# A decoder layer in one kernel on eight cores: the written-out order of its steps, laid out anew for another TensorE clock

## The chip, the cores and the metric

The kernel runs on all 8 cores of one Trainium2 chip, two dies of four cores each. Each core computes one of the 8 batch elements, with no exchange between cores. The metric is the device time of the slowest core in microseconds.

## The reference

One decoder layer with post-normalisation on x of 8 x 256 x 256, all in float32:

```python
x = layernorm(x + mamba2(x))             # two Mamba layers and a final layernorm
x = layernorm(x + xattn(x, ctx, mask))   # 16 heads of 16, keys and values from ctx
x = layernorm(x + ffn(x))                # 256 -> 1024 -> 256, quantised weights and tokens
# one Mamba layer, E = 512 channels, N = 16 states:
xc, z = split(layernorm(x) @ in_w.T)
xc = silu(conv4(xc) + cb);  dt, Bm, Cm = split(xc @ xp_w.T)
dt = softplus(dt @ dtp_w.T + dtp_b)
h_t = exp(dt_t * A) * h_(t-1) + dt_t * xc_t * B_t;   y_t = sum_n h_t * C_t
x = x + ((y + xc * D) * silu(z)) @ out_w.T
# ffn: tokens to 8 bits, weights to {-1, 0, 1}, a 3-tap convolution along the sequence, silu
```

## The kernel before, in words

The sequence is cut into two tiles of 128 positions. A visit is one Mamba layer on one tile, so there are four: v = 0 and 1 are layer 0 on tiles 0 and 1, v = 2 and 3 layer 1. Within a visit the scan over time is cut into 16 units s = 0 to 15. A unit holds two chunks of 128 channels and two states, each 128 positions long, so 128 x 512 elements. A step is written (v, s) below. For each unit:

- `unit_decay` (ScalarE, L1141): four exponentials exp(dt * A), into SBUF for even units and into PSUM for odd ones.
- `unit_input`: dt * xc * B. For even units TensorE makes it with the diagonals of B (L758, on tile 1 also L765 for the carry), into PSUM; for odd units GpSimd multiplies (L1660) rows of B that a DMA has spread over the partitions, and on tile 1 `add_carry` (L1672) adds the carry.
- `scan` (VectorE, L1305): the recurrence.
- `weigh`: state times C, by GpSimd (L1684) for 12 units and by VectorE (L1318) for units 9, 11, 13 and 15, into one of three buffers.
- `add_unit` (TensorE, L779): four transposing adds of the weighted states into y in PSUM.

Around the units stand, per visit: `statistics`, `root` (GpSimd), `normalise`, `turn_x`, `copy_hT`, `project_x`, `copy_x`, `convolve`, `silus`, `project_rows`, `copy_rows`, `turn_rows`, `project_dt`, `softplus` (L1107), `scale_x`, `b_diagonals`, `turn_dtx`, `copy_dtxT` for the inputs, `project_z` (L690), `copy_z` (L1327), `silu_z` (L1093) and `skip` for the gate's other factors. When all 16 units are added, `gate` (VectorE, L1334) multiplies by silu(z), and `turn_gated`, `copy_gated`, `project_out` (L807) and `add_out` (L1339) end the visit; `add_out` of one visit of layer 0 feeds the same tile's visit of layer 1. ScalarE loads a function table at three places in a visit (L1077, L1095, L1109).

Weight preparation for the feed-forward part (`sum_weights`, `mean_weights`, `quantise_weights(k, part)`, L1359 to L1365) and the keys and values lie in visit 0. Attention of tile 0 (`statistics_f`, `norm_f`, `root_f`, `norm_f_add`, `statistics_1`, `root_1`, `norm_1`, `turn_q` L842, `project_q` L853, then per group `scores`, `maximum`, `exps`, `turn_probs`, `copy_probs`, `weigh_values`) is woven into visit 3. Attention of tile 1 and the feed-forward part (`linear_1`, `middle_tap`, `outer_taps`, `silu_hidden`, `largest`, `linear_2` and others) follow the last gate.

What sets the order: one list, `ORDER`, of 711 steps (L83 on). Each engine's program walks the list and issues the steps that are its own, so the list gives four orders at once, one per engine; how steps of different engines stand to each other in it has no effect. Between engines only semaphores order the work; a step waits at its place, and what is behind it on its engine waits too. The waits that matter here, v being the visit and g = 16 v + s a unit's number: a scan needs its input and decay; an input for unit g and a decay wait until scan g - 4 is done (`scanned`); a weighing needs its scan and unit g - 3 added (`y_added`); GpSimd's first input of a visit needs the DMA of B's rows. SP's program (all DMAs) isn't in the list: it has its own order, and its DMAs for a visit wait for `copy_rows`. Some TensorE steps carry extra matmuls of zeros (`keep_clock`, `add_zeros`, L633 and L638), which travel with their step.

Of the kernel before, what the change touches and what calls it, by code (L numbers as in the profile page):

```python
# [98 lines left out]
    ("unit_input", 0, 6), ("weigh", 0, 2), ("softplus", 1), ("unit_input", 0, 8), ("quantise_weights", 0, 2),
    ("first_exponents", 1), ("project_z", 1), ("first_decays", 1), ("quantise_weights", 1, 2), ("unit_decay", 0, 6),  # L100
    ("carry_over", 1, 0), ("unit_input", 0, 9), ("unit_decay", 0, 7), ("scale_x", 1), ("add_unit", 0, 1),
    ("add_unit", 0, 2), ("unit_decay", 0, 8), ("weigh", 0, 3), ("scan", 0, 6), ("unit_decay", 0, 9), ("scan", 0, 7),
    ("weigh", 0, 4), ("add_unit", 0, 3), ("unit_decay", 0, 10), ("scan", 0, 8), ("weigh", 0, 5), ("add_unit", 0, 4),
    ("unit_decay", 0, 11), ("unit_input", 0, 10), ("scan", 0, 9), ("unit_input", 0, 11), ("unit_decay", 0, 12),
    ("unit_input", 0, 12), ("scan", 0, 10), ("unit_input", 0, 13), ("turn_dtx", 1), ("unit_decay", 0, 13),
    ("add_unit", 0, 5), ("scan", 0, 11), ("unit_decay", 0, 14), ("weigh", 0, 6), ("scan", 0, 12),
    ("unit_decay", 0, 15), ("weigh", 0, 7), ("add_unit", 0, 6), ("unit_input", 0, 14), ("copy_dtxT", 1),
    ("scan", 0, 13), ("weigh", 0, 8), ("unit_decay", 1, 0), ("unit_input", 1, 0), ("scan", 0, 14),
    ("unit_input", 0, 15), ("unit_decay", 1, 1), ("add_unit", 0, 7), ("weigh", 0, 9), ("add_unit", 0, 8),
    ("unit_decay", 1, 2), ("weigh", 0, 10), ("unit_input", 1, 2), ("weigh", 0, 11), ("add_unit", 0, 9),  # L110
    ("weigh", 0, 12), ("add_unit", 0, 10), ("scan", 0, 15), ("add_unit", 0, 11), ("weigh", 0, 13), ("weigh", 0, 14),
    ("unit_decay", 1, 3), ("add_unit", 0, 12), ("weigh", 0, 15), ("add_unit", 0, 13), ("unit_input", 1, 1),
    ("add_unit", 0, 14), ("copy_z", 1), ("add_unit", 0, 15), ("gate", 0), ("unit_input", 1, 3), ("scan", 1, 0),
    ("turn_gated", 0), ("skip", 1), ("copy_gated", 0), ("add_carry", 1, 1), ("add_carry", 1, 3), ("scan", 1, 1),
    ("carry_over", 1, 1), ("unit_decay", 1, 4), ("weigh", 1, 0), ("project_out", 0), ("scan", 1, 2),
    ("unit_decay", 1, 5), ("weigh", 1, 1), ("unit_decay", 1, 6), ("add_unit", 1, 0), ("add_out", 0), ("weigh", 1, 2),
    ("unit_input", 1, 4), ("statistics", 2), ("root", 2), ("unit_input", 1, 6), ("scan", 1, 3), ("unit_input", 1, 5),
# [1669 lines left out]
```

How the kernel before makes its waits and increments, by code:

```python
    def after(eng, semaphore, count):  # L494
        if count > 0:
            eng.wait_ge(semaphore, count)
# [63 lines left out]
        @block.sync  # L560
# [14 lines left out]
                sp.dma_start(w[k].rearrange("p (k h) -> p k h", k=(KD, KH)[k]),  # L575
                             d[half].rearrange("(k p) h -> p k h", p=P)).then_inc(ffn_loaded[k], 16)
            sp.dma_start(skip_diag[0][:, :, :], d["skip_diag"][0]).then_inc(skip_diag_loaded[0], 16)
            sp.dma_start(ctxT, d["ctxT"]).then_inc(ctx_wk_loaded, 16)
            for k, tile_of, loaded in ((1, wk, ctx_wk_loaded), (2, wv, wv_loaded)):
                sp.dma_start(tile_of, d["wa"][k].rearrange("(k p) c -> p k c", p=P)).then_inc(loaded, 16)
            sp.dma_start(mask.rearrange("p (t l) -> p t l", t=TILES),
                         d["mask"].rearrange("(t p) c -> p t c", p=P)).then_inc(mask_loaded, 16)
            for v in range(VISITS):
                sp.wait_ge(rows_ready, v + 1)
                sp.dma_start(d["bc_rows"][v], low_rows[XB:XR, :]).then_inc(rows_stored, 16)
                sp.wait_ge(rows_stored, 16 * v + 16)
                after(sp, own_input_ready, UNITS_N // 2 * (v - 1))
# [4 lines left out]
                if v == 1:  # L593
                    sp.wait_ge(v_ps_ready, 1)
                    sp.wait_ge(off_ready, 1)
# [14 lines left out]
                if v == 1:  # L611
                    sp.wait_ge(conv_ready, 2 * TILES)
                    sp.dma_start(conv_diag[:, :, :], d["tap_diag"]).then_inc(tap_diag_loaded, 16)
```

## Time and profile before

| | us |
|---|---|
| median of 3 runs | 230.63 (230.03 to 240.78) |
| the profiled execution | 229.31 |
| its span, first to last instruction, slowest core | 227.6 |
| spans of the other cores | 223.9 to 227.2 |
| granted TensorE clock, mean of a core | 0.977 to 0.992 |
| start of the four gates | 66.4, 99.3, 128.8, 164.8 |

Times in the rows are microseconds from the span's start. A row of a timeline gives start, length, engine, line, operation, output<-inputs, shapes and how many instructions follow each other; in brackets the idle time of the engine before it and what ended it. Engines: PE is TensorE (PEld its weight loads), DVE VectorE, ACT ScalarE, POOL GpSimd. A granted clock of 1.00 is 2.4 GHz, of 0.50 1.2 GHz.

### The profile page before, as it was taken

How to read it: one execution, taken by the hardware profiler on the slowest of the kernel's cores; microseconds unless marked ns; L12 is line 12 of the kernel's file. 1: busy time of each engine (PE TensorE's matmuls, PEld its weight loads, DVE VectorE, ACT ScalarE, POOL GpSimd, SP SyncE). 2: the span in 40 equal slices, each digit the busy share in tenths (PEclk: the TensorE clock that was granted, in tenths of full speed). 3: DMA queues.
4: the chain of work that ended last, by engine and by line, in shares of the span. 5: the costliest groups of instructions: out<-in, count | busy, mean ns of one | idle time of the engine just before them, and what ended most of it. 6: DMA issues, size and time to landing. Idle time of an engine off the chain costs nothing.

```text
span 227.6 us, 3860 instructions; the slowest of 8 cores (223.9 to 227.6 us)
## 1 busy us (share of the span) xinstructions
PE 193.9 (85%) x1294; PEld 144.8 (64%) x1294; DVE 170.1 (75%) x260; ACT 154.0 (68%) x451; POOL 128.7 (57%) x152
## 2 busy tenths in 40 slices
...
DMA packets 7463, 17.14 MB, mean 75 GB/s; under 512 B 866, under 2 KB 4850, under 8 KB 6804
## 3 DMA queue, kind: packets, MB, share of 16 engines
...
## 4 chain that ended last, share of the span: by engine, by line
PE 39%; ACT 28%; DVE 10%; POOL 10%; issue 7%; DMA 3%; POOLq 0%; DVEq 0%; ACTq 0%
ACT d_ps L1141 7%; ACT decay L1141 6%; POOL weighted L1684 6%; PE y_ps L779 4%; ACT c_rows L1187 4%; PE y_ps L633 4%; DMA b_rows<-bc_rows_dram 3%; DVE state L1305 3%; PE u_ps L758 2%; PE u_ps L633 2%; POOL u_sb L1660 2%; DVE state L1514 2%; PE y_ps L898 2%; ACT L1077 2%; PE bank L807 2%
## 5 line engine op out<-in xcount | busy, mean ns | idle before, releaser
L1684 POOL TENSOR_TENSOR weighted<-state,c_rows 128x512 f32<-128x512 f32 x48 | 61.8, 1303 | 7.0 <-PE y_ps L779 5.0
L1660 POOL TENSOR_TENSOR u_sb<-dtx,b_rows 128x512 f32<-128x512 f32 x32 | 43.5, 1366 | 25.4 <-DMA b_rows<-bc_rows_dram 19.6
L1141 ACT ACTIVATE decay<-dt,negA 128x127 f32<-128x127 f32 x128 | 40.6, 392 | 2.3 <-DVE state L1305 2.3
L1305 DVE TENSOR_TENSOR_SCAN state<-d_ps,u_sb 128x512 f32<-128x512 f32 x32 | 38.6, 1207 | 4.3 <-POOL u_sb L1672 3.1
L1305 DVE TENSOR_TENSOR_SCAN state<-decay,u_ps 128x512 f32<-128x512 f32 x32 | 38.5, 1205 | 3.9 <-PE u_ps L765 1.5
L1141 ACT ACTIVATE d_ps<-dt,negA 128x127 f32<-128x127 f32 x128 | 39.4, 357 | 2.7 <-DVE state L1305 2.7
L779 PE MATMUL y_ps<-ident,weighted 128*128 128x128 f32 x256 | 36.8, 281 | 3.4 <-POOL weighted L1684 2.7
L1698 POOL TENSOR_TENSOR ln_rstd<-ln_var,minus_half 128x1 f32<-128x1 f32 x8 | 4.8, 605 | 56.4 <-DVE ln_var L1382 56.4
L779 PEld LDWEIGHTS y_ps<-ident,weighted 128*128 128x128 f32 x256 | 29.9, 145 | 9.3 <-POOL weighted L1684 5.8
L758 PE MATMUL u_ps<-b_diag,dtxT 128*128 128x256 f32 x128 | 33.1, 386 | 2.6 <-DVE state L1305 1.8
L758 PEld LDWEIGHTS u_ps<-b_diag,dtxT 128*128 128x128 f32 x128 | 22.6, 190 | 6.7 <-DVE state L1305 2.2
L1318 DVE TENSOR_TENSOR weighted<-state,c_rows 128x512 f32<-128x512 f32 x16 | 16.9, 1054 | 4.6 <-PE y_ps L779 3.6
L633 PE MATMUL y_ps<-zero_b 128*128 128x512 bf16 x41 | 13.5, 442 | 4.4 <-POOLq L1613 4.4
L672 PE MATMUL bank<-conv_in,conv_diag 128*128 128x128 f32 x128 | 15.0, 275 | 0.3 <-ACT conv_in L1071 0.3
L672 PEld LDWEIGHTS bank<-conv_in,conv_diag 128*128 128x128 f32 x128 | 14.7, 192 | 0.5 <-issue 0.5
L633 PE MATMUL u_ps<-zero_b 128*128 128x512 bf16 x42 | 12.1, 408 | 0.4 <-DVE state L1514 0.4
L1187 ACT ACTIVATE c_rows<-bank,negmax 128x256 f32<-128x256 f32 x20 | 9.2, 475 | 4.2 <-DVE negmax L1428 4.1
L1277 DVE TENSOR_TENSOR b_diag<-ident,bank 128x1024 f32<-128x1024 f32 x4 | 4.8, 1209 | 8.6 <-PE bank L708 8.6
L633 PEld LDWEIGHTS y_ps<-zero_b 128*128 128x128 bf16 x41 | 4.2, 109 | 8.2 <-POOLq L1613 4.4
L658 PEld LDWEIGHTS bank<-hT,w_in 128*128 128x128 f32 x64 | 7.9, 195 | 1.4 <-issue 1.0
L1428 DVE TENSOR_REDUCE negmax<-bank 128x2 f32<-128x512 f32 x10 | 6.4, 677 | 3.0 <-PE bank L875 3.0
L658 PE MATMUL bank<-hT,w_in 128*128 128x128 f32 x64 | 8.2, 278 | 0.4 <-ACT hT L1064 0.4
...
## 6 DMA issues: line engine op xcount, KB each, us to landing
...
conv_diag<-in_ffn_diag SPq DMA_DIRECT2D x1, 768.0 KB, 11.5
...
```

What stands on the lines that cost most here:

```text
L633: pe.matmul(free[:, :], zero_b[:, :], four, start=True, stop=True)
L658: mm = pe.matmul(half_bank(half)[:, e % 2 * W:(e % 2 + 1) * W], w_in[layer(v)][:, k * E + e * P:k * E + (e + 1) * P], hT[:, k, :], start=( ...
L672: mm = pe.matmul(half_bank(half)[:, e % 2 * W:(e % 2 + 1) * W], conv_diag[:, e * CONV + c, :], conv_in[layer(v)][:, e, tile(v) * W + c:til ...
L758: mm = pe.matmul(u_ps[g % 2][:, e * 2 * W:(e + 1) * 2 * W], dtxT[v % 2][:, (chunk(s) + e) * P:(chunk(s) + e + 1) * P], b_diag[v % 2][:, 2 ...
L779: mm = pe.matmul(y_ps[v % 2][:, (chunk(s) + e) * P:(chunk(s) + e + 1) * P], weighted[g % RING][:, e, n, :], ident[:, :], start=False, stop ...
L1141: a = nc.scalar.activation((decay if on_pe(s) else d_ps)[g // 2 % DECAYS][:, e, n, 1:], dt[v % 2][:, chunk(s) + e, 1:], ACT.Exp, scale=neg ...
L1187: a = nc.scalar.activation(probs[i % AHEAD][:, h, :], pair_bank(t, u)[:, h * L:(h + 1) * L], ACT.Exp, bias=negmax[i % AHEAD][:, h:h + 1], ...
L1305: nc.vector.tensor_tensor_scan(state[:, slot(s), :, :].rearrange("p c l -> p (c l)"), (decay if on_pe(s) else d_ps)[g // 2 % DECAYS][:, :, ...
L1318: nc.vector.tensor_tensor(weighted[g % RING][:, :, :, :], state[:, slot(s), :, :].rearrange("p (e n) l -> p e n l", e=2), c_rows[v % 2][:, ...
L1428: nc.vector.tensor_reduce(negmax[i % AHEAD][:, :], pair_bank(t, u)[:, :].rearrange("p (h l) -> p h l", h=2), AX.X, ALU.max, negate=True).t ...
L1660: nc.gpsimd.tensor_tensor(u_sb[g % 2][:, :, :, :], dtx[v % 2][:, chunk(s):chunk(s) + 2, :].unsqueeze(2).to_broadcast([P, 2, 2, W]), b_rows ...
L1684: nc.gpsimd.tensor_tensor(weighted[g % RING][:, :, :, :], state[:, slot(s), :, :].rearrange("p (e n) l -> p e n l", e=2), c_rows[v % 2][:, ...
```

## The change

The list `ORDER` holds the same 711 steps in another order. No step, no wait, no buffer and nothing outside the list changes; SP's program is untouched. The new list was laid out for a TensorE clock of 0.96 to 1.0 of full speed. The moves that the prediction speaks of:

| engine | where | before | after |
|---|---|---|---|
| VectorE | visit 0 | scan (0,0), then mask, mean, quantise (0,0), (0,1), (1,0), scan (0,1) | mask, mean, quantise (0,0), (0,1), (0,2), (1,0), then scan (0,0), (0,1) |
| VectorE | visit 0 | `b_diagonals(1)`, quantise (0,2), (1,2), `scale_x(1)` before scan (0,6) | quantise (1,2) before scan (0,4); `scale_x(1)`, `b_diagonals(1)` before scan (0,11) |
| VectorE | gate 0 | scan (0,15), weigh 13, 15, `copy_z(1)`, gate, scan (1,0) | `copy_z(1)` behind scan (0,7); scan (0,15), (1,0), weigh 13, 15, gate |
| GpSimd | visit 0 | inputs 1, 3, 5, weigh 0, input 7, weigh 1, 2, `first_exponents(1)` | inputs 1, 3, `first_exponents(1)`, inputs 5, 7, weigh 0, 1 |
| TensorE | gate 0 | `turn_gated(0)`, `skip(1)`, `project_out(0)` | `skip(1)` behind `turn_dtx(1)`, long before |
| GpSimd | visit 1 | weigh (1,0), (1,1), (1,2), `root(2)`, input 5, 7 | input 5, 7, `root(2)`, then weigh (1,0) to (1,2) |
| ScalarE | visit 1 | `copy_hT(2)`, decays 7 to 12, `silus(2)`, softplus, decay 13 | `copy_hT(2)`, decays 8 to 11, `negative_A(1)`, `silus(2)`, softplus, decays 12, 13 |
| VectorE | visits 1, 2 | `copy_z(2)` before `add_out(1)` | `copy_z(2)` before `scale_x(2)` |
| TensorE | visit 2 | `project_z(3)` behind `project_rows(3)` | `project_z(3)` before `project_x(3)` |
| VectorE | visit 3 | scans 0 to 3, `add_out(2)`, norm chain, scan 4, `norm_1(0)`, scan 5 | scans 0, 1, `add_out(2)`, norm chain, `norm_1(0)`, scans 2 to 5, maxima 0, 1 |
| TensorE | gate 3 | `turn_gated(3)`, `scores(0,3)`, `project_out(3)`, `weigh_values(0,1)` | `weigh_values(0,1)` behind `add_unit(3,11)`, `scores(0,3)`, `turn_gated(3)`, `project_out(3)` |

Two stretches of the diff, the first visit's start and the start of visit 3:

```diff
@@ -82,127 +82,127 @@
...
-    ("project_dt", 0), ("b_diagonals", 0), ("project_z", 0), ("softplus", 0), ("scale_x", 0), ("sum_weights", 0),
-    ("turn_dtx", 0), ("copy_dtxT", 0), ("turn_x", 1), ("unit_input", 0, 0), ("sum_weights", 1), ("copy_hT", 1),
-    ("unit_decay", 0, 0), ("project_x", 1, 0), ("unit_decay", 0, 1), ("project_keys",), ("copy_z", 0),
-    ("unit_decay", 0, 2), ("scan", 0, 0), ("copy_x", 1, 0), ("project_x", 1, 1), ("copy_keys",), ("mask_off",),
-    ("mean_weights",), ("project_values",), ("quantise_weights", 0, 0), ("quantise_weights", 0, 1),
-    ("convolve", 1, 0), ("copy_values",), ("unit_input", 0, 1), ("copy_x", 1, 1), ("quantise_weights", 1, 0),
-    ("unit_decay", 0, 3), ("convolve", 1, 1), ("unit_input", 0, 3), ("unit_decay", 0, 4), ("scan", 0, 1),
-    ("unit_input", 0, 2), ("quantise_weights", 1, 1), ("unit_decay", 0, 5), ("unit_input", 0, 5),
-    ("unit_input", 0, 4), ("silus", 1), ("scan", 0, 2), ("skip", 0), ("scan", 0, 3), ("weigh", 0, 0),
...
-    ("offset_x", 0), ("unit_decay", 3, 0), ("unit_input", 3, 0), ("gate", 2), ("unit_input", 3, 1),
-    ("unit_decay", 3, 1), ("unit_input", 3, 2), ("scan", 3, 0), ("add_carry", 3, 1), ("unit_decay", 3, 2),
-    ("unit_input", 3, 3), ("turn_gated", 2), ("scan", 3, 1), ("copy_gated", 2), ("add_carry", 3, 3),
-    ("carry_over", 3, 1), ("unit_decay", 3, 3), ("scan", 3, 2), ("unit_input", 3, 5), ("project_out", 2),
-    ("unit_decay", 3, 4), ("scan", 3, 3), ("weigh", 3, 0), ("unit_decay", 3, 5), ("unit_input", 3, 4), ("add_out", 2),
-    ("weigh", 3, 1), ("statistics_f", 0), ("unit_decay", 3, 6), ("skip", 3), ("norm_f", 0), ("root_f", 0),
-    ("unit_decay", 3, 7), ("add_unit", 3, 0), ("add_unit", 3, 1), ("add_carry", 3, 5), ("norm_f_add", 0),
-    ("carry_over", 3, 2), ("unit_input", 3, 6), ("weigh", 3, 2), ("statistics_1", 0), ("scan", 3, 4), ("root_1", 0),
-    ("unit_input", 3, 7), ("norm_1", 0), ("unit_decay", 3, 8), ("unit_input", 3, 8), ("carry_over", 3, 3),
-    ("scan", 3, 5), ("turn_q", 0), ("add_carry", 3, 7), ("add_unit", 3, 2), ("weigh", 3, 3), ("copy_xqT", 0),
-    ("project_q", 0), ("scan", 3, 6), ("weigh", 3, 4), ("add_unit", 3, 3), ("scan", 3, 7), ("copy_q", 0),
...
+    ("turn_rows", 0), ("project_dt", 0), ("b_diagonals", 0), ("softplus", 0), ("scale_x", 0), ("turn_dtx", 0),
+    ("sum_weights", 0), ("unit_decay", 0, 0), ("copy_dtxT", 0), ("unit_decay", 0, 1), ("sum_weights", 1),
+    ("turn_x", 1), ("unit_input", 0, 0), ("unit_decay", 0, 2), ("project_z", 0), ("unit_decay", 0, 3), ("copy_z", 0),
+    ("copy_hT", 1), ("project_keys",), ("project_values",), ("copy_keys",), ("mask_off",), ("mean_weights",),
+    ("project_x", 1, 0), ("copy_values",), ("quantise_weights", 0, 0), ("project_x", 1, 1), ("copy_x", 1, 0),
+    ("convolve", 1, 0), ("quantise_weights", 0, 1), ("copy_x", 1, 1), ("silus", 1), ("quantise_weights", 0, 2),
+    ("convolve", 1, 1), ("quantise_weights", 1, 0), ("skip", 0), ("unit_input", 0, 1), ("scan", 0, 0),
+    ("project_rows", 1), ("unit_input", 0, 2), ("unit_input", 0, 3), ("copy_rows", 1), ("scan", 0, 1),
+    ("project_dt", 1), ("silu_z", 0), ("project_z", 1), ("quantise_weights", 1, 1), ("scan", 0, 2), ("softplus", 1),
+    ("unit_input", 0, 4), ("first_exponents", 1), ("unit_input", 0, 5), ("scan", 0, 3), ("unit_input", 0, 6),
+    ("unit_decay", 0, 4), ("quantise_weights", 1, 2), ("unit_input", 0, 7), ("first_decays", 1), ("unit_decay", 0, 5),
+    ("scan", 0, 4), ("unit_decay", 0, 6), ("scan", 0, 5), ("weigh", 0, 0), ("unit_input", 0, 8), ("unit_decay", 0, 7),
...
+    ("carry_over", 3, 0), ("offset_x", 0), ("unit_input", 3, 0), ("gate", 2), ("offset_x", 1), ("turn_gated", 2),
+    ("scan", 3, 0), ("unit_input", 3, 1), ("copy_gated", 2), ("unit_decay", 3, 2), ("project_out", 2),
+    ("add_carry", 3, 1), ("unit_input", 3, 3), ("scan", 3, 1), ("unit_decay", 3, 3), ("unit_decay", 3, 4),
+    ("add_out", 2), ("unit_input", 3, 5), ("unit_input", 3, 2), ("statistics_f", 0), ("unit_decay", 3, 5),
+    ("unit_input", 3, 4), ("norm_f", 0), ("root_f", 0), ("add_carry", 3, 3), ("norm_f_add", 0), ("carry_over", 3, 1),
+    ("add_carry", 3, 5), ("statistics_1", 0), ("carry_over", 3, 2), ("carry_over", 3, 3), ("root_1", 0),
+    ("norm_1", 0), ("turn_q", 0), ("weigh", 3, 0), ("scan", 3, 2), ("copy_xqT", 0), ("project_q", 0), ("scan", 3, 3),
+    ("weigh", 3, 1), ("add_unit", 3, 0), ("copy_q", 0), ("unit_input", 3, 6), ("unit_decay", 3, 6), ("scan", 3, 4),
+    ("weigh", 3, 2), ("scores", 0, 0), ("unit_decay", 3, 7), ("scan", 3, 5), ("unit_input", 3, 7),
+    ("unit_decay", 3, 8), ("add_unit", 3, 1), ("maximum", 0, 0), ("unit_input", 3, 9), ("add_unit", 3, 2),
+    ("maximum", 0, 1), ("unit_input", 3, 8), ("exps", 0, 0), ("scan", 3, 6), ("add_carry", 3, 7), ("weigh", 3, 3),
+    ("exps", 0, 1), ("turn_probs", 0, 0), ("scan", 3, 7), ("copy_probs", 0, 0), ("turn_probs", 0, 1), ("weigh", 3, 4),
...
```

## Rows read from the trace of the kernel before

**Rows 1.** The page's first part: busy us, share of the span, instructions of an engine.
```profile
PE 193.9 (85%) x1294; PEld 144.8 (64%) x1294; DVE 170.1 (75%) x260; ACT 154.0 (68%) x451; POOL 128.7 (57%) x152
```

**Rows 2.** Windows cut at the four gates: length, busy us (instructions) by engine, granted clock.
```profile
core 2: us, PE busy (x) PEld busy (x) DVE busy (x) ACT busy (x) POOL busy (x), PEclk, DMA share, GB/s
...
26.10:66.40 40.30, 33.05 (x207) 26.63 (x206) 35.57 (x35) 31.97 (x95) 28.75 (x23) 1.00 0.61 188
66.40:99.30 32.90, 30.36 (x208) 26.12 (x208) 27.59 (x29) 28.60 (x84) 29.23 (x34) 1.00 0.15 50
99.30:128.80 29.50, 28.14 (x189) 23.37 (x190) 25.21 (x30) 25.15 (x71) 26.76 (x25) 1.00 0.10 18
128.80:164.80 36.00, 32.81 (x207) 25.75 (x207) 32.00 (x40) 27.63 (x96) 30.82 (x36) 0.95 0.14 53
164.80:225.50 60.70, 48.16 (x368) 28.92 (x366) 40.98 (x114) 27.26 (x83) 4.29 (x7) 0.96 0.00 1
```

**Rows 3.** Timeline of VectorE, visit 0: start, length, instruction, idle before it.
```profile
26.06 1.22 DVE L1305 TENSOR_TENSOR_SCAN state<-decay,u_ps 128x512 f32<-128x512 f32 x1 [0.93 <-ACT decay L1141]
...
30.64 2.34 DVE L1359 TENSOR_SCALAR state<-state,w_recip 128x2048 f32<-128x2048 f32 x1
33.01 1.23 DVE L1362 TENSOR_SCALAR state<-state 128x2048 f32<-128x2048 f32 x1
...
35.35 1.22 DVE L1305 TENSOR_TENSOR_SCAN state<-d_ps,u_sb 128x512 f32<-128x512 f32 x1
```

**Rows 4.** Timeline of GpSimd, visit 0.
```profile
29.40 2.49 POOL L1660 TENSOR_TENSOR u_sb<-dtx,b_rows 128x512 f32<-128x512 f32 x2 [18.30 <-DMA b_rows<-bc_rows_dram]
...
62.13 2.94 POOL L1684 TENSOR_TENSOR weighted<-state,c_rows 128x512 f32<-128x512 f32 x2 [1.08 <-PE y_ps L779]
```

**Rows 5.** Timeline of ScalarE around softplus of visits 2 and 3.
```profile
88.86 0.60 ACT L1107 ACTIVATE dt<-bank 128x512 f32<-128x512 f32 x1 [1.25 <-PE bank L715]
...
90.77 1.24 ACT L1141 ACTIVATE d_ps<-dt,negA 128x127 f32<-128x127 f32 x4
91.95 1.26 ACT L1141 ACTIVATE decay<-dt,negA 128x127 f32<-128x127 f32 x4
...
123.52 0.60 ACT L1093 ACTIVATE zs<-y_ps 128x512 f32<-128x512 f32 x1 [0.64 <-PE y_ps L690]
...
125.78 0.60 ACT L1107 ACTIVATE dt<-bank 128x512 f32<-128x512 f32 x1 [0.37 <-PE bank L715]
```

**Rows 6.** Timeline of VectorE, visit 3: scans (3,1) to (3,2), the first add, scan (3,5).
```profile
131.99 1.22 DVE L1305 TENSOR_TENSOR_SCAN state<-d_ps,u_sb 128x512 f32<-128x512 f32 x1 [0.86 <-POOL u_sb L1672]
133.13 1.19 DVE L1305 TENSOR_TENSOR_SCAN state<-decay,u_ps 128x512 f32<-128x512 f32 x1
...
135.35 0.40 DVE L1339 TENSOR_TENSOR xm<-bank,xm 128x256 f32<-128x256 f32 x1
...
143.26 1.21 DVE L1305 TENSOR_TENSOR_SCAN state<-d_ps,u_sb 128x512 f32<-128x512 f32 x1
```

**Rows 7.** Windows of TensorE alone: length, busy us (instructions), granted clock.
```profile
61.40:66.40 5.00, 3.93 (x31) 1.00 0.00 0
139.10:142.20 3.10, 1.25 (x6) 1.00 0.00 0
142.20:145.30 3.10, 3.09 (x15) 0.52 0.00 0
```

**Rows 8.** Timelines behind the last gate: VectorE, TensorE, ScalarE.
```profile
173.97 0.41 DVE L1386 TENSOR_SCALAR b_diag<-b_diag,ln_mean,rstd_keep 128x256 f32<-128x256 f32 x1
...
175.73 0.38 PE L842 MATMUL u_ps<-ident,b_diag 128*128 128x128 f32 x2
...
197.54 1.28 ACT L1230 ACT_TABLE_LOAD   x1
```

More of the change, by code:

```diff
@@ L99 @@
[L99 to L117, printed above, removed]
-    ("normalise", 2), ("negative_A", 1), ("scan", 1, 4), ("turn_x", 2), ("add_unit", 1, 1), ("copy_hT", 2),
@@ L149 @@
-    ("unit_input", 2, 15), ("add_unit", 2, 7), ("scan", 2, 14), ("add_unit", 2, 8), ("add_unit", 2, 9),
-    ("weigh", 2, 10), ("project_rows", 3), ("scan", 2, 15), ("project_z", 3), ("copy_rows", 3), ("weigh", 2, 12),
-    ("weigh", 2, 11), ("silu_z", 2), ("turn_rows", 3), ("add_unit", 2, 10), ("silu_z", 3), ("add_unit", 2, 11),
-    ("weigh", 2, 13), ("project_dt", 3), ("weigh", 2, 14), ("b_diagonals", 3), ("add_unit", 2, 12),
-    ("add_unit", 2, 13), ("softplus", 3), ("scale_x", 3), ("first_exponents", 3), ("weigh", 2, 15), ("turn_dtx", 3),
@@ L199 @@
-    ("project_o", 1), ("largest", 0, 1), ("add_o", 1), ("turn_largest", 0), ("scale_first",), ("root_2", 1),
-    ("norm_2", 1), ("scale_rows", 0), ("quantise", 1), ("turn_tokens", 1), ("quantise_hidden", 0, 0),
+    ("tap_diagonals", 0, 1), ("copy_hT", 0), ("project_x", 0, 0), ("root", 1), ("project_x", 0, 1),
+    ("tap_diagonals", 0, 2), ("copy_x", 0, 0), ("convolve", 0, 0), ("tap_diagonals", 0, 3), ("copy_x", 0, 1),
+    ("normalise", 1), ("negative_A", 0), ("silus", 0), ("convolve", 0, 1), ("project_rows", 0), ("copy_rows", 0),
```

164 lines of the change are left out of this document (92 added, 72 removed).

## The prediction

> **What bounds the kernel now.** I read the page's busy shares first. No engine is the bound of the whole: TensorE 85%, VectorE 75%, ScalarE 68%, GpSimd 57% [rows 1]. So I cut the span at the four gates (the instruction that ends a visit, L1334) and looked at each visit alone [rows 2]. Visit 2 (99.3 to 128.8) takes 29.5 us with TensorE at 28.1, GpSimd at 26.8 and VectorE and ScalarE at 25.2: that is what a visit costs when it is well packed. Visit 0 takes 40.3, visit 1 32.9, visit 3 36.0 (attention of tile 0 is woven in), and the rest after the last gate 60.7. The reader is to see that a new order can win little in visit 2 and must win in the others, where no engine is busy for more than 33.1 of 40.3, 30.4 of 32.9, 32.8 of 36.0.
>
> Then I read the engines' timelines against the new order, engine by engine, and walked each engine's new program with the durations of the rows: a step starts when its engine is free and its waits are met. As many instructions as before, all of the same size; only positions change, so each term below is a wait that goes or comes. The walk is checked at the places where an engine is saturated. The units are: a scan every 1.14 us (131.99 to 133.13) [rows 6], a unit's four exponentials every 1.18 us (90.77 to 91.95) [rows 5], a GpSimd unit every 1.25 us (2.49 for two) [rows 4].
>
> **Visit 0.** VectorE now does four of the weight quantisations before its first scan, GpSimd gets `first_exponents(1)` ahead of its third input. The first scan ran at 26.06, the second only at 35.35, since the quantisations lay between them [rows 3]. After: the mean of the weights is there at 29.8, but quantisation (0,0) meets GpSimd's two inputs, 29.40 to 31.9 [rows 4], which already stretched it to 2.34 us against 1.23 for its fellow [rows 3]; so it ends at 33.0 again, three more end at 36.4, and scan (0,3) ends at 36.4 + 3 x 1.14 + 1.14 (a quantisation) + 1.2 = 42.1. GpSimd's input (0,7) waits for that scan. From there GpSimd owes 17 units (5 inputs, 12 weighings) x 1.25 = 21.2, 0.25 for the carry and 1.1 behind quantisation (1,2): 42.2 + 22.6 = 64.8. Beside VectorE's weighings two of its units took 2.94 [rows 4]; on eight of the 17 that is 8 x 0.22 = 1.8, of which I take half, since before they met only in the last four. Last weighing 65.7, the adds behind it and the gate about 66.5: **no gain** against 66.4. The ends: 64.5 if GpSimd is never held (1.9 early), 68.5 to 69.3 if all 17 run at 1.47 (2.1 to 2.9 late). I take the middle, where the rows with mixed company lie. What is won is work done ahead: scan (1,0), `copy_z(1)` and `skip(1)` are already behind.
>
> **Visit 1.** `skip(1)` no longer stands between `turn_gated(0)` and the out-projection, and `root(2)` no longer behind three weighings: `copy_hT(2)` 0.6 early. Then ScalarE: before, six units' exponentials ran before the SiLU table; now four and `negative_A` (0.5). 0.6 + 2 x 1.18 - 0.5 = 2.4: softplus(2) at 86.5 instead of 88.86 [rows 5]. But unit (1,12) is now behind it, so the exponentials of (1,13) come at 89.6 instead of 90.77 [rows 5], 1.2 ahead. `copy_z(2)` (0.6) lies in VectorE's wait for softplus, and weighings 11 and 13 stand behind scans 13 and 15, which saves a wait of 0.2 for TensorE's adds: the gate is **1.4 ahead** (ends: 0 if the lead is lost to contention, 3.3 with the early end of visit 0).
>
> **Visit 2.** `copy_z(2)` and `skip(2)` are gone from the path gate, `add_out(1)`, `copy_hT(3)`: 2.4 ahead there. ScalarE's chain from there to silus(3) holds the same instructions. `silu_z(3)` waited 0.64 for `project_z(3)` (before 123.52) [rows 5]; that product is now far ahead, and `project_rows(3)` is met sooner: softplus(3) **3.3 ahead** of 125.78. SP's program is not in the list, so its queue only shifts with `copy_rows(3)`: the broadcast rows of B, which GpSimd's first input of visit 3 waits for, land 2.3 ahead.
>
> **Visit 3.** Scan (3,1), behind that input, at 129.5 (131.99). `add_out(2)` now follows it at once, before it stood behind two scans (135.35) [rows 6]: 4.6 ahead. The normalisation chain from there to `norm_1(0)` took 7.9 with one scan in it (135.35 to 143.26) [rows 6]; without it 6.8, and some 1.2 less since GpSimd's inputs and weighings no longer stand in front of its two roots. Then the three scans that were put behind it: 130.7 + 5.6 + 3.4 = 139.7 for scan (3,5), which ran at 143.26: 3.6 ahead. `turn_q(0)` is 6 ahead, so scores and maxima fall between scans that wait for exponentials. VectorE's list from scan (3,5) to the gate is the same length (11 scans, 4 weighings, 6 maxima). TensorE has little to do while the chain runs. Before the same place cost the clock: busy 1.25 of 3.10 us, then 3.1 us at 0.52 of full speed, so nearly all at 1.2 GHz [rows 7]. I expect that again, a little longer for there is more behind it, price 0.9. Gate 3: 3.6 - 0.9 - 0.1 = **2.6 ahead** (ends 0 and 4.5).
>
> **After the last gate.** `scores(0,3)` and `weigh_values(0,1)` are out of the way before the gate's output is projected. `turn_q(1)` came 10.9 after the gate (164.8 to 175.73) and 1.3 after its input was written (173.97 + 0.41) [rows 2, 8], since TensorE's queue was late. That wait goes, and the out-projection itself starts 0.2 earlier: **1.5**. In the tail, maxima and exponentials of tile 1 give way to the first feed-forward half; ScalarE's list up to the SiLU table (197.54) [rows 8] is as long as before, **0.3** early. From `largest(0,0)` on nothing changes within an engine.
>
> **Sum.** 2.6 + 1.5 + 0.3 = 4.4. The walk has each hand-over at its shortest; I take 0.3 off for each of the three visits in which it leads: 3.5. The profiled execution took 229.31 (span 227.6, 1.7 around it): 225.8. The median of the runs is 1.3 above it, 230.63: **227.1**.
>
> Two rules weighed. The Trainium skill ("SBUF — State Buffer", Who interferes with whom) has VectorE and GpSimd take a shared pair of ports as a lock for a whole instruction. The rows agree in kind (2.34 against 1.23) but not in size for weighings, where GpSimd lost 0.22 a unit, not a whole 0.7. By the rule, `scale_x` and four weighings would hold GpSimd for 5 x 0.7 = 3.5 in visit 0 instead of my 0.9, and the time would be 229.7, which is the first rival's. The Trainium skill ("TensorE: Matmul & The Clock Gate", Part 4: PE-mode transpose) says that a transpose does not count as work for the clock. The row of 61.40 to 66.40, nearly all transposing adds, has the clock at 1.00 [rows 7] and speaks against it; by the rule visit 0's adds would run at half speed, and that is the last rival.
>
> **The rivals.**
> Nearly no change (229 to 231.5). The visits end when ScalarE and VectorE have done their 25 to 28 us, and order moves only waits; a lead is eaten at the next saturated engine. For it: visit 2's packing [rows 2]. Against it: visits 0, 1 and 3 have 3 to 7 us free on every engine. Leads kept only after the gate, 1.8 less 0.9: 229.7. Chance 0.24.
> Clearly faster (below 225.5). GpSimd is not held in visit 0, gate 0 is 1.9 early and all that follows keeps it: 227.1 - 1.9 - 0.9 = 224.3. For it: before, GpSimd was free for 11.5 of visit 0's 40.3 us [rows 2]; against: the 17 units in a row. Chance 0.22.
> Slower: GpSimd becomes the bound of visit 0. Place: input (0,7) to weighing (0,14), without a gap. Price: 17 times what a unit takes over the 1.30 that I have in the sum. It decides from 3.5 / 17 = 0.2 over, a mean of 1.50; the pair beside weighings took 1.47 each [rows 4], and at 1.6 for all it is 17 x 0.3 = 5.1 late, 227.1 + 5.1 = 232.2. For it: the first scan is ten us later [rows 3], so no weighing can start before 44. Against: only six of VectorE's instructions there read two operands beside it. Chance 0.09.
> Slower by the clock: from 41 to 46 TensorE has two inputs and little else, falls to 1.2 GHz and stays there to the gate. It was busy 33.05 of visit 0's 40.30 us [rows 2], 7.2 free; T us at half speed cost T/2. It decides from T/2 = 7.2 + 3.5, 21 us; all 22.7 from 43.7 to the gate would be 4.1 late, 231.2. The fall in the trace lasted about 3.1 us [rows 7]. Chance 0.04.
> That the order does not do what it says can't be: the list is what all engines' programs are read from, and the cores' granted clocks (0.977 to 0.992) lie in the range it was laid out for.
>
> **How the numbers follow.** Forecast (225.5 to 229) 0.41, no change 0.24, clearly faster 0.22, the two slower ones 0.13. Below 223.3 I leave 0.09, above 231.5 0.09. The measurement of this kernel can tell about 2% from no change: under 226.0 lie the faster rival and 0.10 of the forecast, 0.32; above 235.2 lie 0.05; 0.63 between.
>
> **What would show it.** In the profile after: scan (0,0) at about 36, GpSimd without a gap from 43 to 66, gate 0 at 66 to 67, gate 1 near 98, softplus(3) near 122.5, `add_out(2)` near 131 directly behind scan (3,1), gate 3 near 162, `turn_q(1)` near 171.5. It is wrong if gate 0 is later than 68.5 or earlier than 65, if the lead at softplus(3) is gone by gate 3, or if the clock falls in visit 0 or in the tail.

## The result, and the profile after

The changed kernel is slower: 250.45 us median (248.39 to 251.88) against 230.33, a ratio of 1.088 [1.078, 1.098]. I had forecast 227.1, a range of 223.3 to 231.5 and a chance of 0.05 for slower. The profiled execution took 248.39 us, its span is 246.6 (core 0).

The profile's first part, of the changed kernel: busy time, and the granted clock in 40 slices.

```profile
PE 217.2 (88%) x1294; PEld 163.1 (66%) x1294; DVE 170.3 (69%) x260; ACT 155.2 (63%) x451; POOL 127.5 (52%) x152
...
PEclk9999988888888888868888886588888999997997
```

Against [rows 1] only TensorE's times have grown, products and weight loads: 193.9 to 217.2 for the same 1294 products. The clock row says why: from the sixth slice to about the thirty-first TensorE is granted 8 tenths. The windows of the changed kernel, cut at its gates as in [rows 2]:

```profile
26.10:67.70 41.60, 39.78 (x219) 31.64 (x217) 36.80 (x36) 30.55 (x88) 28.39 (x23) 0.83 0.48 156
67.70:106.10 38.40, 36.37 (x208) 30.71 (x208) 26.12 (x30) 27.89 (x80) 28.86 (x34) 0.81 0.17 42
106.10:140.70 34.60, 33.68 (x189) 28.56 (x190) 24.70 (x28) 26.50 (x74) 25.84 (x25) 0.78 0.12 24
140.70:184.30 43.60, 39.11 (x220) 30.08 (x220) 32.60 (x40) 27.38 (x92) 30.66 (x36) 0.76 0.11 37
184.30:244.00 59.70, 47.44 (x348) 28.34 (x348) 40.71 (x114) 26.58 (x81) 4.30 (x7) 0.95 0.00 1
```

TensorE is busy 36.4 of 38.4 us in visit 1 and 33.7 of 34.6 in visit 2: it has become the bound there. The other engines' sums are within 1.5 us of those of [rows 2]. Of visit 2 on this core, 1.3 us are a fall to 0.50 for 3.4 us at 107.4; the seven other cores had no such fall there and took 33.3.

Where the level begins and ends (windows of the same core):

```profile
22.00:25.00 3.00, 2.83 (x10) 1.80 (x11) 2.16 (x1) 3.00 (x12) 0.00 (x0) 1.00 0.74 292
25.00:28.50 3.50, 3.50 (x18) 3.02 (x17) 2.83 (x4) 2.56 (x6) 2.68 (x2) 1.00 1.07 303
28.50:29.25 0.75, 0.75 (x8) 0.75 (x8) 0.39 (x3) 0.57 (x2) 0.00 (x0) 1.00 0.72 122
29.25:31.00 1.75, 1.75 (x16) 1.75 (x15) 1.72 (x2) 0.55 (x3) 0.00 (x0) 0.82 1.01 265
188.00:191.50 3.50, 3.50 (x27) 2.94 (x28) 1.49 (x5) 2.19 (x8) 0.22 (x1) 0.81 0.02 5
191.50:194.00 2.50, 2.50 (x30) 1.42 (x25) 1.52 (x6) 0.31 (x2) 1.03 (x2) 0.97 0.00 0
```

So there is a third granted level, 0.81, between the two of 2.4 and 1.2 GHz. All eight cores took it between 28.6 and 29.5 us and left it between 191.2 and 192.1, with TensorE as busy behind that as ahead of it.

What stood ahead of the fall, in TensorE's timeline after and, below it, before:

```profile
22.44 1.03 PE L758 MATMUL u_ps<-b_diag,dtxT 128*128 128x256 f32 x4
23.31 1.88 PE L690 MATMUL y_ps<-w_mix,hT 128*128 128x512 f32 x4
25.02 1.89 PE L824 MATMUL y_ps<-c_rows 128*128 128x256 f32 x8
26.75 1.89 PE L833 MATMUL u_ps<-c_rows 128*128 128x256 f32 x8
```

```profile
19.81 1.88 PE L690 MATMUL y_ps<-w_mix,hT 128*128 128x512 f32 x4
21.52 0.81 PE L633 MATMUL u_ps<-zero_b 128*128 128x512 bf16 x3
...
22.61 0.81 PE L633 MATMUL u_ps<-zero_b 128*128 128x512 bf16 x3
...
24.95 1.13 PE L658 MATMUL bank<-hT,w_in 128*128 128x128 f32 x8 [0.18 <-ACT hT L1064]
25.91 1.89 PE L824 MATMUL y_ps<-c_rows 128*128 128x256 f32 x8
27.64 1.05 PE L658 MATMUL bank<-hT,w_in 128*128 128x128 f32 x8
29.85 0.35 PE L817 MATMUL y_ps<-abs_sum,ones 128*128 128x2 f32 x2 [1.15 <-ACT kx L1156]
30.06 1.97 PE L833 MATMUL u_ps<-c_rows 128*128 128x256 f32 x8
```

In the changed list `project_z(0)` (L690), `project_keys` (L824) and `project_values` (L833) follow each other without a gap. Before, six products of zeros (L633) and some short steps stood between the first two, and a half of `project_x(1)` and a wait of 1.15 us ahead of the third.

### The profile page after: what moved, and what is told of

Read it like the earlier page. It is cut to its first block, busy times and chain, and to the rows that moved or that the text cites. A ratio compares the mean times of both kernels' runs of the same rounds, so it can differ in the third digit from the quotient of the medians.

```text
span 246.6 us, 3860 instructions; the slowest of 8 cores (244.4 to 246.6 us)
## 1 busy us (share of the span) xinstructions
PE 217.2 (88%) x1294; PEld 163.1 (66%) x1294; DVE 170.3 (69%) x260; ACT 155.2 (63%) x451; POOL 127.5 (52%) x152
## 4 chain that ended last, share of the span: by engine, by line
PE 45%; POOL 22%; issue 15%; ACT 9%; DVE 7%; POOLq 1%; ACTq 0%; DVEq 0%
POOL weighted L1684 13%; POOL u_sb L1660 6%; PE y_ps L779 5%; PE u_ps L758 5%; PE y_ps L633 4%; PE bank L672 3%; PE bank L658 2%; PE bank L872 2%; ACT c_rows L1187 2%; PE bank L807 2%; PE y_ps L898 2%; PE bank L884 2%; DVE state L1514 2%; PE y_ps L690 2%; ACT state L1224 1%
## 5 line engine op out<-in xcount | busy, mean ns | idle before, releaser
L1660 POOL TENSOR_TENSOR u_sb<-dtx,b_rows 128x512 f32<-128x512 f32 x32 | 43.4, 1363 | 17.1 <-DMA b_rows<-bc_rows_dram 14.5
L1141 ACT ACTIVATE decay<-dt,negA 128x127 f32<-128x127 f32 x128 | 40.5, 390 | 2.0 <-DVE state L1305 1.9
L779 PE MATMUL y_ps<-ident,weighted 128*128 128x128 f32 x256 | 40.8, 310 | 1.1 <-POOL weighted L1684 1.1
L758 PE MATMUL u_ps<-b_diag,dtxT 128*128 128x256 f32 x128 | 40.4, 453 | 1.4 <-DVE state L1305 1.4
L779 PEld LDWEIGHTS y_ps<-ident,weighted 128*128 128x128 f32 x256 | 34.1, 158 | 6.8 <-POOL weighted L1684 4.2
L758 PEld LDWEIGHTS u_ps<-b_diag,dtxT 128*128 128x128 f32 x128 | 27.3, 228 | 7.7 <-DVE state L1305 2.6
L1318 DVE TENSOR_TENSOR weighted<-state,c_rows 128x512 f32<-128x512 f32 x16 | 16.3, 1020 | 7.6 <-PE y_ps L779 3.7
L633 PE MATMUL y_ps<-zero_b 128*128 128x512 bf16 x41 | 14.2, 462 | 4.4 <-POOLq L1613 4.4
L672 PE MATMUL bank<-conv_in,conv_diag 128*128 128x128 f32 x128 | 17.2, 300 | 0.0
L672 PEld LDWEIGHTS bank<-conv_in,conv_diag 128*128 128x128 f32 x128 | 16.8, 215 | 0.1
L633 PE MATMUL u_ps<-zero_b 128*128 128x512 bf16 x42 | 12.0, 410 | 0.4 <-DVE state L1514 0.4
L1277 DVE TENSOR_TENSOR b_diag<-ident,bank 128x1024 f32<-128x1024 f32 x4 | 4.9, 1217 | 10.2 <-PE bank L708 10.2
L633 PEld LDWEIGHTS y_ps<-zero_b 128*128 128x128 bf16 x41 | 4.4, 114 | 8.6 <-POOLq L1613 4.4
L1196 ACT ACTIVATE pT<-bank 128x512 f32<-128x512 f32 x10 | 5.6, 598 | 5.7 <-PE bank L884 5.7
L658 PEld LDWEIGHTS bank<-hT,w_in 128*128 128x128 f32 x64 | 8.5, 212 | 0.8 <-issue 0.6
## 6 DMA issues: line engine op xcount, KB each, us to landing
state<-in_ffn_w SPq DMA_DIRECT2D x2, 1024.0 KB, 11.6
```

The costliest lines, as they stand in the source:

```text
L633: pe.matmul(free[:, :], zero_b[:, :], four, start=True, stop=True)
L658: mm = pe.matmul(half_bank(half)[:, e % 2 * W:(e % 2 + 1) * W], w_in[layer(v)][:, k * E + e * P:k * E + (e + 1) * P], hT[:, k, :], start=( ...
L672: mm = pe.matmul(half_bank(half)[:, e % 2 * W:(e % 2 + 1) * W], conv_diag[:, e * CONV + c, :], conv_in[layer(v)][:, e, tile(v) * W + c:til ...
L758: mm = pe.matmul(u_ps[g % 2][:, e * 2 * W:(e + 1) * 2 * W], dtxT[v % 2][:, (chunk(s) + e) * P:(chunk(s) + e + 1) * P], b_diag[v % 2][:, 2 ...
L779: mm = pe.matmul(y_ps[v % 2][:, (chunk(s) + e) * P:(chunk(s) + e + 1) * P], weighted[g % RING][:, e, n, :], ident[:, :], start=False, stop ...
L1141: a = nc.scalar.activation((decay if on_pe(s) else d_ps)[g // 2 % DECAYS][:, e, n, 1:], dt[v % 2][:, chunk(s) + e, 1:], ACT.Exp, scale=neg ...
```

## The experiments

The first theory, A: that run of three projections brings the 0.81, and the 0.81 is the loss. Rivals: B, the order itself is slow; C, another stretch brings the clock down. From the first four runs came D: both, added. Lists are spliced at a gate: "up to gate(0)" is all that a list issues up to that step, "rest" what remains, in the other list's order. In the counts, a pair is cores 0-1, 2-3, 4-5 or 6-7 of one execution; in every execution counted either both cores of a pair had it or neither.

**TensorE's head put back, in the changed kernel.**

```diff
 TensorE's list, behind project_dt(0)
-turn_dtx(0) turn_x(1) unit_input(0,0) project_z(0) project_keys project_values mean_weights project_x(1,0) (1,1)
+project_z(0) turn_dtx(0) turn_x(1) unit_input(0,0) project_x(1,0) project_keys project_x(1,1) mean_weights project_values
```

> The changed kernel, with one thing put back: TensorE's own list up to convolve(1,1) runs in the order of before (project_z(0) ahead of turn_dtx(0), the halves of project_x(1) around project_keys and mean_weights, project_values behind). All other engines and all that follows on TensorE stay as in the changed kernel. Theory A (the changed kernel's 0.81 clock starts in the run of project_z(0), project_keys and project_values without a gap at 22 to 29 us, and the lost time is that clock): no 0.81 from 30 us on, cores' mean granted clock 0.96 to 0.99, time 223 to 230 us. Theory B (the order itself is slow, the clock is only a companion of it): 244 to 251 us. Theory C (the clock falls to 0.81 whatever stands there, because of other stretches of visit 0 or 1): 0.81 appears later, by 75 us at the latest, and the time is 242 to 250 us.

No 0.81 in 16 pairs, but 243.5 us, 1.054 [1.049, 1.060]. In the profile gate 0 came at 71.9 to 74.3 us on seven cores and at 81.6 on core 2, presumably as this head does not fit the other engines' changed lists (what it waits for was not followed up), so its time says little; its visit 3 took 39.4 to 40.8 us without 0.81. A has the clock right and the time wrong.

**The changed head alone, in the kernel before** (the diff above reversed, with `copy_keys` and `copy_values` ahead of `copy_x(1)`).

> The kernel before, with one thing taken over from the changed one: TensorE's own list up to convolve(1,1) runs in the changed order (turn_dtx(0), turn_x(1), unit_input(0,0), then project_z(0), project_keys, project_values, mean_weights, project_x(1), convolve(1) in one run), with copy_keys and copy_values ahead of copy_x(1) on ScalarE, without which the lists would block each other. All else as before. Theory A: the granted clock goes to 0.81 near 30 us on all cores and stays there for most of the program, mean 0.83 to 0.88, time 243 to 252 us though the later order is the old one. Theories B and C: no 0.81 at 30 us; B gives 229 to 234 us, since the later order is the old one; C has the clock where it was before, 0.97 to 0.99.

Two executions: 230.8 us with no 0.81, and 244.4 with cores 0 and 1 at 0.81 (spans 242) beside six cores at 0.97 to 1.0 (224 to 230). So the fall comes to a pair and by chance. It needed counting, below.

**Spliced at gate 0, both ways.**

```diff
-ORDER = changed
+ORDER = before up to gate(0), rest of changed
+ORDER = changed up to gate(0), rest of before
```

> The list of before up to gate(0), then the remaining steps in the changed order. Theory A: visits 1 to 3 in the changed order run at the clock of before (0.96 to 0.99), time 224 to 230 us. Theory B: the changed order of visits 1 to 3 costs its 14 us here too, 240 to 246 us at a clock near 0.98. Theory C: the clock falls to 0.81 somewhere in visits 1 to 3, 236 to 246 us.

> The changed list up to gate(0), then the remaining steps in the order of before. Theory A: 0.81 from 30 us on, held through visits 1 to 3, mean clock 0.83 to 0.88, time 243 to 252 us with the old order of visits 1 to 3. Theory B: 229 to 234 us. Theory C: as A in the clock if it is a stretch of visit 0, no 0.81 if it is one of visits 1 to 3.

The first: 237.8 us, 1.030 [1.024, 1.035], clock 0.97, visit 3 in 39.4 to 42.2 us: B holds in part. A fourth execution took 255.04 us, with the four cores of one die at a mean of 0.81. The second: 242.8 us; cores at 0.81 have spans of 239 to 241, the others of the same kernel 226 to 233. A holds in part too: that is D.

**The changed kernel again, on another chip.**

> The changed kernel once more, nothing edited, to have it beside the others on one chip and to see whether any core of any execution runs it without the 0.81 clock. Theory D (two causes that add: the 0.81 clock costs 11 to 14 us, and the changed order of visits 1 and 3 costs 6 to 8 us even at the full clock): cores at 0.81 have spans of 244 to 250 us, cores that escape it 231 to 236 us. Theory A (only the clock): cores that escape it 224 to 229 us. If none escapes, this run tells nothing between them and the one with zeros between the products has to.

Its profiled execution had no core at 0.81 and took 236.96 us, against 230.45 for before there. Three more had one to three pairs at 0.81 and took 249.3 to 251.7. The windows of the execution at the full clock (core 5, span 235.2):

```profile
26.10:67.20 41.10, 36.73 (x221) 28.84 (x219) 36.19 (x36) 30.84 (x89) 29.09 (x23) 0.96 0.58 174
67.20:100.90 33.70, 30.70 (x208) 26.17 (x208) 26.40 (x30) 27.77 (x80) 28.97 (x34) 1.00 0.18 48
100.90:130.80 29.90, 27.50 (x190) 23.58 (x191) 25.20 (x29) 26.25 (x74) 26.23 (x25) 1.00 0.17 56
130.80:172.90 42.10, 36.02 (x219) 27.41 (x217) 32.53 (x39) 27.10 (x92) 31.52 (x36) 0.88 0.06 18
172.90:233.00 60.10, 46.84 (x348) 27.52 (x348) 40.90 (x114) 26.75 (x81) 4.29 (x7) 0.97 0.00 1
```

These three profiles, each of its slowest core, split the loss (from unrounded gates). From before's gates (66.4, 99.3, 128.8, 164.8, end 227.6) to these: +0.8 to gate 0, +0.7 in visit 1, +0.4 in visit 2, +6.1 in visit 3, -0.5 behind it: 7.6. From these to the 0.81 execution: +0.5, +4.7, +4.7 (1.3 of it core 0's fall to 0.50), +1.4, 0: 11.4. D is right, and the order's own loss lies in visit 3. There, in VectorE's, ScalarE's and TensorE's timelines and TensorE's windows of the same execution:

```profile
133.81 1.22 DVE L1305 TENSOR_TENSOR_SCAN state<-d_ps,u_sb 128x512 f32<-128x512 f32 x1 [0.78 <-POOL u_sb L1672]
135.02 0.42 DVE L1339 TENSOR_TENSOR xm<-bank,xm 128x256 f32<-128x256 f32 x1
...
142.06 1.21 DVE L1305 TENSOR_TENSOR_SCAN state<-decay,u_ps 128x512 f32<-128x512 f32 x1
...
145.42 1.19 DVE L1305 TENSOR_TENSOR_SCAN state<-d_ps,u_sb 128x512 f32<-128x512 f32 x1
150.43 1.29 DVE L1428 TENSOR_REDUCE negmax<-bank 128x2 f32<-128x512 f32 x2 [3.82 <-PE bank L875]
```

```profile
142.48 0.38 ACT L1172 ACTIVATE zs<-y_ps 128x256 f32<-128x256 f32 x1 [4.99 <-PE y_ps L842]
145.10 0.39 ACT L1178 ACTIVATE dtxT<-y_ps 128x256 f32<-128x256 f32 x1 [2.23 <-PE y_ps L853]
```

```profile
141.97 0.48 PE L842 MATMUL y_ps<-ident,b_diag 128*128 128x128 f32 x2 [3.71 <-DVE b_diag L1386]
```

```profile
139.00:142.90 3.90, 0.48 (x2) 0.91 0.00 0
142.90:152.00 9.10, 8.99 (x31) 0.50 0.00 0
152.00:155.00 3.00, 3.00 (x23) 0.93 0.00 0
```

`add_out(2)` does stand directly behind scan (3,1), and scan (3,5) comes 14.6 us behind gate 2, before 14.5 (143.26 less 128.8 [rows 2, 6]): no lead. The loss lies behind it: from scan (3,5) to gate 3 27.5 us (172.9 less 145.42), before 21.5 (164.8 less 143.26). While VectorE runs the normalisation, ScalarE's list stands 5.0 us at `copy_xqT(0)` with the exponentials behind it, and TensorE's 3.7 us at `turn_q(0)` with `add_unit(3,0)` behind it. TensorE's clock then goes to 0.50 (1.2 GHz), 7 to 10 us long, on all eight cores, and VectorE's first maxima wait 3.8 us for the scores.

**Hole or half clock? Visit 3 and the tail alone in the changed order, without and with zeros.**

```diff
-ORDER = before
+ORDER = before up to gate(2), rest of changed
 # the second kernel, in turn_q(t), besides:
+                if t == 0:
+                    add_zeros(y_ps[1], 12)
                 pe.wait_ge(xq_ready, t + 1)
```

> The list of before up to gate(2), then the remaining steps (visit 3 and the tail) in the changed order. Theory D: visit 3 takes 38 to 41 us from gate 2 to gate 3 instead of 34.4 to 36.0, with the granted clock near 0.5 (1.2 GHz) for some 7 us on every core after a hole in TensorE of 3 to 4 us; the tail is 1 us shorter; time 232 to 236 us. Theory A (a wrong order of visit 3 is not the cause, only 0.81 is): 227 to 230 us.

> As the kernel with the list of before up to gate(2), and twelve products of zeros (some 3.3 us of TensorE) stand ahead of turn_q(0), where TensorE sits idle until the normalisation chain is done. If the half clock is what visit 3 loses by: no fall there, gate 2 to gate 3 in 35 to 37 us, time 3 to 4 us below the kernel without the zeros. If the hole itself (ScalarE and VectorE standing still behind the normalisation chain) is what it loses by: no fall either, but less than 1.5 us below it.

Without the zeros 235.0 and 235.4 us where no core was at 0.81, visit 3 in 40.5 to 41.6, the half clock on every core (3.4 to 6.8 us). With them 1.017 [1.012, 1.022], 233.2 to 235.6 us where no core was at 0.81, and no fall in visit 3 on any core (core 1 shown):

```profile
129.10:168.20 39.10, 35.47 (x240) 26.31 (x239) 32.71 (x39) 28.25 (x97) 31.01 (x36) 1.00 0.14 50
```

```profile
ACT zs L1174 <- PE y_ps L844: 4.9, 1, 4.9
```

Visit 3 takes 39.1 us on all eight cores at 1.00 throughout, and ScalarE still waits 4.9. Against the 34.4 to 36.0 of before, 3.1 to 4.7 us remain at the full clock, and the half clock costs 1.4 to 2.5 more. So the half clock is the smaller part here: the zeros took 0.9 us off the time (middle of the executions without 0.81, 235.2 to 234.2), inside what was expected if the hole counts. That the remainder is the hole is read from the waits; no run has taken the hole alone away.

**Visit 3 put back, in the changed kernel.**

```diff
-ORDER = changed
+ORDER = changed up to gate(2), before up to gate(3), rest of changed
```

> The changed list up to gate(2), visit 3 up to gate(3) in the order of before, then the tail in the changed order. Theory D with visit 3's order as the main loss at the full clock: cores that escape the 0.81 clock have gate 2 to gate 3 in 34.4 to 36 us and spans of 226 to 230 us, 5 to 6 us below the changed kernel's 232 to 235; cores at 0.81 stay above 238. If the loss is rather what the first visits leave behind (late input rows, another state of the queues): gate 2 to gate 3 stays at 39 to 42 us and the spans at 231 to 236.

Gate 2 to gate 3 took 34.5 to 36.0 us on the four cores at the full clock (spans 227 to 231); four were at 0.81 (36.8 to 36.9 us). The one execution without 0.81 took 234.15, spans 227 to 232. So on these four cores it is visit 3's order, not what the earlier visits leave.

**The changed tail alone.**

```diff
-ORDER = before
+ORDER = before up to gate(3), rest of changed
```

> The list of before up to gate(3), then the tail in the changed order: the one term of the prediction's sum (1.5 and 0.3 us behind the last gate) that the runs so far bear out. Gate 3 where it is before (161.6 to 164.8), from there to the end 60.5 to 61.5 us instead of 62.2 to 62.8 us; time 1 to 2 us below before, 228.5 to 229.5 us. If the tail of the changed list is shorter only because less is left for it when gate 3 is late: no gain, 230 to 231 us.

No gain: 1.008 [1.005, 1.011], and 62.1 to 62.6 us from gate 3 to the end on cores at the full clock, before 62.3 to 62.8. `turn_q(1)`, whose lead was forecast, came 11.3 us behind gate 3, before 10.9 (175.73 less 164.8 [rows 2, 8]). Two cores were at 0.81 from 13 to 172 us, here with the head of before.

**What brings 0.81 on.** Zeros that cut the run, in the changed kernel, and data in place of zeros, in the kernel before:

```diff
 # changed kernel, project_keys and project_values
                 pe.wait_ge(ctx_wk_loaded, 32)
+                keep_clock(y_ps[1], 4)
...
                 pe.wait_ge(wv_loaded, 16)
+                keep_clock(u_ps[1], 4)
 # kernel before; keep_data is a full-width product of w_in with itself
-                    keep_clock(y_ps[1], 6)
+                    keep_data(y_ps[1], 2)
-                    keep_clock(y_ps[1], 2)
+                    keep_data(y_ps[1], 1)
-                    keep_clock(u_ps[0], 5)
+                    keep_data(u_ps[0], 1)
 # and twice in turn_dtx(0)
-                    keep_clock(u_ps[0], 3)
+                    keep_data(u_ps[0], 1)
```

> The changed kernel with four products of zeros ahead of project_keys and four ahead of project_values (1 us each): TensorE stays as busy, but its run of products with data is cut twice. If 0.81 comes from products with data that follow each other (the skill's peak-current rule): fewer cores fall to 0.81, those that don't have spans of 232 to 237 us (theory D) or 225 to 230 us (theory A). If it comes from TensorE being busy, with whatever data: all cores at 0.81 from 30 us on as in the changed kernel, 249 to 253 us.

> The kernel before in its own order, but the nineteen products of zeros that its first visit runs between 14 and 23 us are six products of a loaded matrix with itself (full width, about the same 5 us of TensorE), their results unused as those of the zeros were. If 0.81 comes from products with data that follow each other: it shows on some cores in most executions (before: in 2 executions of 18), from 20 to 32 us on, cores that have it have spans of 236 to 242 us, and those that don't 224 to 229. If it comes from how busy TensorE is, or has nothing to do with the zeros: as rare as in before, 229 to 232 us.

The zeros: 238.3 us, 1.033 [1.030, 1.037], 2 of 20 pairs at 0.81 (the changed kernel 5 of 16 there). The data: 230.8 us, none of 16 pairs at 0.81 where before had 16 of 44. That is the opposite of what I expected of it. Then both again, with the changed kernel and the changed head alone, for counts on one chip:

> The changed kernel a third time, nothing edited, for the count of core pairs at 0.81 (so far the clock has come and gone in the pairs 0-1, 2-3, 4-5, 6-7) beside before and three others on one chip. If the changed head of TensorE's list (project_z(0), project_keys and project_values without a gap) brings 0.81 on more often: a larger share of its pairs than of before's, at least twice it unless before's is already over a half. If the chip alone decides: the same share, within the scatter of some thirty pairs. Spans at the full clock 231 to 236 us, at 0.81 244 to 250.

> The kernel before with the changed head of TensorE's list up to convolve(1,1), as in the earlier run, in more executions. If that head brings 0.81 on: a share of pairs near that of the changed kernel, onset at 27 to 30 us, spans 239 to 243 us at 0.81 and 224 to 230 without. If something behind the head does it: a share near that of before.

> The changed kernel with four products of zeros ahead of project_keys and four ahead of project_values, in more executions. If the run of products with data counts: fewer pairs at 0.81 than the changed kernel, near before's share. If the zeros don't matter: the changed kernel's share. Spans at the full clock 232 to 236 us.

> The kernel before with six products of a loaded matrix in place of the nineteen of zeros between 14 and 23 us, in more executions. On the last chip none of its 16 pairs was at 0.81, of before's 44 sixteen were; the 0.81 seen there in a profile began at 13 us, ahead of everything that is edited here. If that none was chance: the share of before. If the products in place of zeros keep 0.81 away: again none or nearly none while before has some. Time without it 229 to 231.5 us.

| kernel | us, median | pairs at 0.81 | span at 0.81 | span at the full clock |
|---|---|---|---|---|
| changed | 249.39 | 23 of 24 | 244 to 248 | 232.5, 232.8 |
| before, changed head | 243.52 | 21 of 32 | 239 to 243 | 224 to 229 |
| changed, zeros between | 237.78 | 0 of 24 | | 232 to 237 |
| before, data for zeros | 230.26 | 0 of 48 | | 225 to 230 |
| before | 229.85 | 1 of 68 | | |

The view of the cores for the second row's profiled execution shows one pair at the level, in an otherwise undisturbed kernel:

```profile
core 2: 225.8 us, clock 0.997
core 3: 228.7 us, clock 0.977
core 4: 240.3 us, clock 0.867
core 5: 240.6 us, clock 0.864
core 6: 227.9 us, clock 0.985
core 7: 224.5 us, clock 0.989
```

And the run cut by zeros, in TensorE's timeline of the third (core 0):

```profile
23.19 1.88 PE L690 MATMUL y_ps<-w_mix,hT 128*128 128x512 f32 x4
24.90 1.03 PE L633 MATMUL y_ps<-zero_b 128*128 128x512 bf16 x4
25.77 1.89 PE L825 MATMUL y_ps<-c_rows 128*128 128x256 f32 x8
27.49 1.03 PE L633 MATMUL u_ps<-zero_b 128*128 128x512 bf16 x4
28.36 1.89 PE L835 MATMUL u_ps<-c_rows 128*128 128x256 f32 x8
```

TensorE is as busy as in the changed kernel, two of the 7.1 us from L690 to L835 are zeros, and the 0.81 is gone: 11.6 us back for two lines. The head alone brings it on in a kernel whose other order is the old one. On this chip that settles A's first half this far: the changed head brings it on, zeros within it keep it away, and the share of time that TensorE is busy is not what decides. But that any run of products with data without a gap does it is not so. With data for zeros (fourth row, core 2) TensorE's work from 14.0 to 25.1 us is products with data and short transposes, without a gap and without zeros, and no pair had the level:

```profile
14.00:25.10 11.10, 11.10 (x45) 1.00 0.75 223
```

What sets the three projections apart from that stretch is open, and a gap in place of the zeros was not tried. The Trainium skill ("TensorE: Matmul & The Clock Gate", Seeing it yourself) has such a level, 13/16 by a peak-current limiter, for a whole die while several cores run dense products, and not for zeros. The level and the zeros agree with these runs. The whole die does not here (one pair), nor that it is held while the load lasts: in the first profile it ended with TensorE busy on both sides (2.5 of 2.5 us behind 191.5).

## Why the prediction was wrong

**The clock.** The step that failed first: "That the order does not do what it says can't be [...] the cores' granted clocks (0.977 to 0.992) lie in the range it was laid out for." I took the clock of before as given for the new order, though the order changes how often the clock falls (23 of 24 pairs against 1 of 68 on one chip). My rival by the clock had 1.2 GHz from 41 us on and 4.1 us; the granted clock was 0.81 from 29 on, and cost 11.4 between the slowest cores. The walk used TensorE's full-clock durations in visits where it is busy 28.1 of 29.5 us [rows 2]: there was no slack to take up 23% longer products.

**Visit 3.** "Gate 3: [...] **2.6 ahead**" is 8.1 late at the full clock, 6.1 of it in this visit. Two steps failed. Scan (3,5) was to run 3.6 ahead; it came as long behind gate 2 as before. And from there to the gate I had "the same length" and 0.9 for the clock; it took 6.0 longer. The price of the fall is part of that: I had 0.9, for about 3.1 us at half speed [rows 7]; it lasted 6.8 us on seven cores and 10.2 on the slowest, and a fall of 3.4 to 6.8 cost 1.4 to 2.5 in the pair of runs with and without zeros. On the slowest core 42.1 is 3.0 above the 39.1 without a fall, so there it is about half of the 6.1. The other part, 3.1 to 4.7 us, is there at the full clock. I put it down to this, which is argued from the waits: I walked VectorE's list and let ScalarE and TensorE follow it, and by scan (3,5) these two had stood for 4 to 5 us each with this visit's units in their queues.

**Visit 0.** No gain forecast, 0.8 later at the full clock: within the ends given, and by the mechanism that was forecast. GpSimd works from 43.5 to 65.9 us with one wait of 0.7, at about 1.3 us a unit (core 5; the sum has 1.30). At 0.81 the gate comes at 67.4 to 69.4, on three cores past the 68.5 that was named as a sign of being wrong. So is a fall of the clock in this visit, and it came: to 1.2 GHz at 45 to 47 us on six cores of the execution at the full clock, for 3.4 to 6.8 us. But before has one too, at 41 to 43 us on five cores; I had read core 2 alone, which has none. The reading of GpSimd's pair at 62.13 [rows 4] left out the other side: VectorE's two weighings beside it took 1.3 and 1.5 us in place of 0.7, so most of the hold fell on VectorE.

**Visits 1 and 2.** Forecast were gate 1 1.4 ahead and softplus(3) 3.3 ahead; at the full clock the visits are 0.7 and 0.4 longer than before. The two softplus steps in ScalarE's timeline of that execution (core 5):

```profile
88.39 0.60 ACT L1107 ACTIVATE dt<-bank 128x512 f32<-128x512 f32 x1 [1.87 <-PE bank L715]
...
125.87 0.60 ACT L1107 ACTIVATE dt<-bank 128x512 f32<-128x512 f32 x1
```

Softplus(2) was to come at 86.5 and is 0.5 ahead of before, softplus(3) at 122.5 and is 0.1 behind [rows 5]. So the leads were mostly gone by these steps. Which hand-over eats them was not isolated.

**The tail.** 1.8 forecast, 0.5 measured on the slowest core. Alone it brings nothing: the wait in front of `turn_q(1)` that was to go stayed (11.3 us behind the gate, 9.4 forecast).

**The rivals and chances.** The price of "GpSimd becomes the bound of visit 0" did not come about. "Nearly no change" named the right reason for visits 1 and 2, that a lead is eaten at the next engine. No rival had a loss in visit 3, where the order was changed most, so 0.05 for slower had no ground.
